# Grouped convolution on sixteen 32x32 tiles of TensorE, read from x where it lies

**Trace summary.** How to read it: one execution, slowest core, us unless ns; L and a number is a source line. 1 busy time by engine, 2 the same in 40 slices (tenths; PEclk the granted TensorE clock), 3 DMA queues, 4 the chain that set the end, 5 groups by cost and what they waited for, 6 DMA issues and landing times. The chain is left out here.

```text
span 2575.3 us, 63837 instructions
## 1 busy us (share of the span) xinstructions
PE 2034.6 (79%) x24134; PEld 1222.4 (47%) x24134; DVE 1765.8 (69%) x3549; ACT 1322.1 (51%) x2849; POOL 1072.2 (42%) x1400
## 2 busy tenths in 40 slices
PE   5588878887888888866788106999998389999996
PEld 4466656655665566545677102444443133333332
DVE  5588888888888888943455794666676445665653
ACT  6577767766776777633455432444443034333330
POOL 0488878887888888820000222222220031111100
PEclk8799999999999999967899557999999689999997
DMA  8200002200320032035444772244443323444434
GB/s 250 67 22 22 22 20 69 72 22 20 81 59 22 21 81 60 20 91 169 171 174 174 303 312 102 63 139 143 135 133 116 106 79 100 127 116 122 134 90 108
DMA packets 316088, 266.18 MB, mean 103 GB/s; under 512 B 198800, under 2 KB 291600, under 8 KB 314640
## 3 DMA queue, kind: packets, MB, share of 16 engines
q1 hardware_dynamic: 315792, 262.17, 32.7%
HBM read 104.48 MB, written 100.66 MB: 80 GB/s over the span
## 5 line engine op out<-in xcount | busy, mean ns | idle before, releaser
L1300 POOL TENSOR_SCALAR l_x<-l_x,l_scale,l_shift 128x384 f32<-128x384 f32 x192 | 156.3, 814 | 599.7 <-PE banks L1527 599.7
L436 POOL TENSOR_TENSOR at_prob<-at_prob,at_inv 128x512 f32<-128x512 f32 x288 | 294.5, 1044 | 107.5 <-DVE at_inv L581 105.0
L505 ACT ACTIVATE at_prob<-at_prob 128x512 f32<-128x512 f32 x288 | 182.0, 632 | 270.3 <-DVE at_prob L571 270.3
L1490 PE MATMUL banks<-l_a,l_taps 128*32 128x384 f32 x3456 | 310.6, 490 | 8.4 <-ACT l_r L1350 8.4
L1505 PE MATMUL banks<-l_above,l_taps 128*32 128x384 f32 x1728 | 307.0, 488 | 3.5 <-ACT l_above L1364 1.8
L1505 PE MATMUL banks<-l_below,l_taps 128*32 128x384 f32 x1728 | 305.7, 488 | 0.0
L1360 ACT ACTIVATE l_above<-l_below 96x384 f32<-96x384 f32 x144 | 75.5, 525 | 416.4 <-DVE l_below L1433 416.4
L1433 DVE SCALAR_TENSOR_TENSOR l_below<-banks,l_b,l_old 128x384 f32<-128x384 f32 x144 | 88.9, 618 | 218.4 <-PE banks L1505 188.5
L1419 DVE COPY l_old<-l_a 32x384 f32<-32x384 f32 x576 | 208.5, 362 | 26.1 <-ACT l_a L1337 14.9
L415 POOL TENSOR_TENSOR at_turn<-at_turn,at_tables 128x256 f32<-128x256 f32 x292 | 219.5, 774 | 1.0 <-ACT at_turn L476 1.0
L568 DVE TENSOR_REDUCE at_top<-banks 128x8 f32<-128x512 f32 x240 | 163.7, 682 | 74.0 <-PE banks L652 73.4
(11 more groups left out here) (163 smaller groups left out, 4747.4 us busy)
## 6 DMA issues: line engine op xcount, KB each, us to landing
l_x<-x_mid SPq DMA_DIRECT2D x48, 768.0 KB, 4.1
l_rows<-l_r SPq DMA_DIRECT2D x768, 48.0 KB, 2.0
c_raw<-x_rows SPq DMA_DIRECT2D x32, 768.0 KB
at_k_bd<-at_k SPq DMA_DIRECT2D x1168, 16.0 KB, 1.8
load_raw<-in_x SPq DMA_DIRECT2D x36, 512.0 KB, 4.5
x_rows<-x_res SPq DMA_DIRECT2D x24, 768.0 KB, 4.7
y<-c_y SPq DMA_DIRECT2D x32, 576.0 KB
bn_y<-y SPq DMA_DIRECT2D x8, 2304.0 KB, 13.8
```

The costliest lines, as they stand in the source:

```text
L436: nc.gpsimd.tensor_tensor(prob[i][p][:, :, :], prob[i][p][:, :, :], inv[i][p][:, :].unsqueeze(2).broadcast_to([P, HEADS, WIN]), ALU.mult). ...
L505: nc.scalar.activation(prob[j % 2][p][:, :, :], prob[j % 2][p][:, :, :], ACT.Exp).then_inc(s["exped"], 1)
L1490: last = nc.tensor.matmul(grid(acc(k)[block_rows(c), :]), e[:, dy + 1, dx, :], a[:, k % A_RING, rows_, dx:dx + SIDE], start=(dy, dx) == TA ...
```

**Starting point.**

| | before |
|---|---|
| median of 3 runs | 2578.72 us (2578.7 to 2581.68) |
| the profiled execution, its time | 2577.2 us |
| the profiled execution, its span | 2575.3 us |
| PE busy, share of the span | 2034.6 us, 79% |
| DVE busy, share | 1765.8 us, 69% |
| ACT busy, share | 1322.1 us, 51% |
| POOL busy, share | 1072.2 us, 42% |
| mean granted clock of TensorE | 0.922 |
| DMA, bytes moved and mean rate | 266.18 MB, 103 GB/s |

**Task.**

```python
def _L1_conv_ref(x, w, b, gamma, beta):          # w is (3, 3, 4, 128)
    C_IN, C_OUT, GROUPS, K = (128, 128, 32, 3)
    y = jax.lax.conv_general_dilated(x, w, window_strides=(1, 1), padding='SAME',
        dimension_numbers=('NHWC', 'HWIO', 'NHWC'), feature_group_count=GROUPS) + b
    mean = jnp.mean(y, axis=(0, 1, 2))
    var = jnp.var(y, axis=(0, 1, 2))
    y = (y - mean) * jax.lax.rsqrt(var + EPS) * gamma + beta
    return jax.nn.relu(y)
...
x = x + _L0_conv_ref(_gn(x), ...)
x = x + _L1_conv_ref(_gn(x), ...)     # _gn: group norm without scale and shift, groups of 4 channels
x = x + _L2_conv_ref(_gn(x), ...)
x = x + _L3_conv_ref(_gn(x), ...)
```

**Patch.** x_rows, its copies and its loads are gone. GpSimd adds minus the mean to x in place, 1,536 columns at a time, and the batch norm takes it off again when it adds y. The convolution reads x where it lies: for each group of 16 image rows, nine taps are each applied by sixteen float32 matmuls, on 32x32 tiles of the array. The row tile is a quarter of the channels, the column tile 4 of the 16 image rows; each row tile has a PSUM bank of its own, and two sets of four banks take turns. The high and low parts are gone. The weights of a tap are a 32x32 block, in which only the blocks of 4 channels on its diagonal are not zero. y has the layout of x. The diff, cut to its core:

```diff
                 spread(n + 2, j % 2)
-                at = row.r * ROW_STEPS + j - ROW_STEPS
-                if row.b and at >= 0 and at % 2 == 0 and at // 2 < ROW_COPIES:
-                    sp.wait_ge(s["added"], TILES * row.b + 1)
-                    to, source = row_copy(sh, x_rows, row.b - 1, at // 2)
-                    sp.dma_start(to, source).then_inc(s["gathered"], 16)
 
             all_steps(sp, prologue, step, lambda row: None)
-            sp.wait_ge(s["gathered"], 16 * ROW_COPIES * (B - 1))
...
+C1_T = 4
+C1_ROWS = C1_T * TR
+C1_SPAN = C1_T * TILE
+C1_GROUPS = IMG // C1_SPAN
+QUARTER = P // 4
+Y_RING = 3
...
-            def load(u):
-                if u >= units:
-                    return
-                b, cb = where(u)
-                if u >= 2:
-                    sp.wait_ge(s["lo"], 2 * (u - 1))
-                if u == (B - 1) * BLOCKS_C:
-                    sp.wait_ge(s["gathered"], 16 * ROW_COPIES)
-                sp.dma_start(raw[:, u % 2, :, :].rearrange("p g c -> p (g c)"),
-                             x_rows[b, :, CB * cb:CB * (cb + 1)].rearrange("r c g x -> r c (g x)"))\
-                    .then_inc(x_in[u % 2], 16)
-
-            for u in range(3):
-                load(u)
-            for u in range(units):
-                load(u + 3)
-                if u < ROW_COPIES:
-                    to, source = row_copy(sh, x_rows, B - 1, u)
-                    sp.dma_start(to, source).then_inc(s["gathered"], 16)
...
+            for g in range(groups):
+                for r in range(4):
+                    sp.wait_ge(s["y_kept"], 4 * g + r + 1)
+                    sp.dma_start(y_dram[quarter(r), g * C1_SPAN:(g + 1) * C1_SPAN].rearrange("j (c n) -> c j n", c=C1_T),
+                                 y[:, g % Y_RING, r, :]).then_inc(y_out[g % Y_RING], 16)
...
+            for g in range(groups):
+                b = g // C1_GROUPS
+                at = sh.x[:, g * C1_SPAN:(g + 1) * C1_SPAN]
+                nc.gpsimd.tensor_scalar(at, at, sh.gshift[:, b:b + 1], None, ALU.add).then_inc(s["centred"], 1)
...
-                nc.scalar.activation(ring_hi[:, h % C1_RING, :, 1:1 + SIDE],
-                                     raw[:, u % 2, h % 2 * HALF:(h % 2 + 1) * HALF, :], ACT.Identity,
-                                     bias=minus[:, column(u)]).then_inc(s["hi"], 1)
...
+            for g in range(groups):
+                b = g // C1_GROUPS
+                if g >= Y_RING:
+                    act.wait_ge(y_out[g % Y_RING], 64 * (g // Y_RING))
+                    act.wait_ge(s["counted"], 4 * (g - Y_RING + 1))
+                for r in range(4):
+                    act.wait_ge(s["conv"], 4 * g + r + 1)
+                    nc.scalar.activation(y[:, g % Y_RING, r, :], sh.bank[4 * (g % 2) + r][:, 0:TILE], ACT.Identity,
+                                         scale=scale[:, r * B + b:r * B + b + 1], bias=bias[:, r:r + 1])\
+                        .then_inc(s["y_kept"], 1)
...
-                nc.vector.scalar_tensor_tensor(
-                    ring_lo[:, h % C1_RING, :, 1:1 + SIDE], raw[:, u % 2, h % 2 * HALF:(h % 2 + 1) * HALF, :],
-                    minus[:, column(u)], as_f32(ring_hi[:, h % C1_RING, :, 1:1 + SIDE]),
-                    ALU.add, ALU.subtract).then_inc(s["lo"], 1)
...
+            for g in range(groups):
+                for r in range(4):
+                    dve.wait_ge(s["y_kept"], 4 * g + r + 1)
+                    at = (r * groups + g) * 6
+                    nc.vector.bn_stats(sh.stats[:, at:at + 6], y[:, g % Y_RING, r, :]).then_inc(s["counted"], 1)
...
-                for dx in range(3):
-                    at = (slice(None), h % C1_RING, slice(t % 2 * 4, t % 2 * 4 + 4), slice(dx, dx + SIDE))
-                    last = split_product(nc, out, w_hi[:, cb, dx, :], w_lo[:, cb, dx, :], ring_hi[at], ring_lo[at],
-                                         start=dx == 0, stop=dx == 2)
-                last.then_inc(s["conv"], 1)
...
+            taps = [(0, 0)] + [(dy, dx) for dy in (0, -1, 1) for dx in (-1, 0, 1) if dy or dx]
+            for g in range(groups):
+                b, at = g // C1_GROUPS, g % C1_GROUPS
+                image = sh.x[:, b * IMG:(b + 1) * IMG].rearrange("p (r c) -> p r c", c=SIDE)
+                pe.wait_ge(s["centred"], g + 1 if at == C1_GROUPS - 1 else g + 2)
+                if g == 1:
+                    pe.wait_ge(s["tables"], 1)
+                if g >= 2:
+                    pe.wait_ge(s["y_kept"], 4 * (g - 1))
+                for n, (dy, dx) in enumerate(taps):
+                    c0, c1 = max(0, -dx), SIDE - max(0, dx)
+                    for r in range(4):
+                        for c in range(C1_T):
+                            top = C1_ROWS * at + TR * c
+                            r0, r1 = max(0, -dy - top), TR - max(0, top + TR + dy - SIDE)
+                            out = sh.bank[4 * (g % 2) + r][quarter(c), 0:TILE].rearrange("p (r c) -> p r c", c=SIDE)
+                            last = nc.tensor.matmul(
+                                out[:, r0:r1, c0:c1], w[quarter(r), dy + 1, dx + 1, :],
+                                image[quarter(r), top + r0 + dy:top + r1 + dy, c0 + dx:c1 + dx], start=n == 0,
+                                stop=n == len(taps) - 1, skip_group_check=True)
+                        if n == len(taps) - 1:
+                            last.then_inc(s["conv"], 1)
...
+APPLY_N = IMG // 2
+APPLY_PARTS = 6
...
+        def x_of(n):
+            return sh.x[:, n * part:(n + 1) * part]
+
+        def y_of(n):
+            return y[:, n // APPLY_PARTS % 2, n % APPLY_PARTS * part:(n % APPLY_PARTS + 1) * part]
+
+        def minus_mean(n):
+            b = n // (2 * APPLY_PARTS)
+            return sh.gshift[:, b:b + 1]
...
-                    sp.dma_start(y[:, m % 3], y_dram[m // 2, :, :, g:g + APPLY_G, :]).then_inc(y_in[m % 3], 16)
...
+                load(m + 2)
+                at = slice(m * APPLY_N, (m + 1) * APPLY_N)
                 sp.dma_start(x_dram[:, at], sh.x[:, at]).then_inc(s["stored"], 16)
-                load(m + 3)
             sp.wait_ge(s["stored"], 16 * halves)
...
+                    nc.gpsimd.tensor_scalar(x_of(n), x_of(n), minus_mean(n), None, ALU.subtract)\
+                        .then_inc(s["uncentred"], 1)
                     pool.wait_ge(s["relu"], n + 1)
-                    nc.gpsimd.tensor_tensor(rows_of(n), rows_of(n), y[:, n // FIT % 3, n % FIT, :, :], ALU.add)\
-                        .then_inc(s["by_pool"], 1)
+                    pool.wait_ge(s["uncentred"], n // 3 + 1)
+                    nc.gpsimd.tensor_tensor(x_of(n), x_of(n), y_of(n), ALU.add).then_inc(s["by_pool"], 1)
...
-                    nc.vector.tensor_tensor(rows_of(n), rows_of(n), y[:, n // FIT % 3, n % FIT, :, :], ALU.add)\
+                    nc.vector.scalar_tensor_tensor(x_of(n), y_of(n), minus_mean(n), x_of(n), ALU.subtract, ALU.add)\
...
-        y = nc.dram_tensor("y", [images, P, FIT, GROUPS, SIDE], F32, kind="Internal").ap()
-        x_rows = nc.dram_tensor("x_rows", [images, SPAN, P, GROUPS, SIDE], F32, kind="Internal").ap()
+        y = nc.dram_tensor("y", [P, sh.tokens], F32, kind="Internal").ap()
```

More of the change, by code:

```diff
@@ L43 @@
 C_ID, C_GAVG = 0, 128
-C_SAME, C_OWN, C_END = 256, 352, 592
+C_SAME, C_OWN, C_END = 256, 384, 608
 T_CQ, T_SQ, T_CK, T_SK, T_LIM, T_END = 0, 64, 128, 192, 256, 320
@@ L54, in constants @@
     out[:, C_GAVG:C_GAVG + P] = (c[:, None] // 4 == c[None] // 4) * 0.25
-    rows, own = np.arange(OUT_P), np.arange(2 * P - CB)
-    out[:OUT_P, C_SAME:C_SAME + OUT_P] = (rows[:, None] % CB == rows[None] % CB) / np.float32(FIT)
-    out[:OUT_P, C_OWN:C_END] = (rows[:, None] % CB == own[None] - (P - CB)) / np.float32(FIT)
+    own = np.arange(2 * P - QUARTER)
+    out[:, C_SAME:C_SAME + P] = (c[:, None] % QUARTER == c[None] % QUARTER) / np.float32(4)
+    out[:, C_OWN:C_END] = (c[:, None] % QUARTER == own[None] - (P - QUARTER)) / np.float32(4)
     return out
@@ L301, in tile_before, with attention_stage @@
         return self.b * TILES + (self.r - 1) * 4 + 1 + i
-def attention_stage(sh, w_dram, b_dram, tables_dram, x_rows):
+def attention_stage(sh, w_dram, b_dram, tables_dram):
     nc, B = sh.nc, sh.images
@@ L338, in attention_stage @@
             "normed", "turned", "copied", "pv", "o_buf", "projected", "added",
-            "counted", "gathered")}
+            "counted")}
         kbd_in = [sh.sem(f"at_kbd_in{i}") for i in range(2)]
@@ L712, in _ @@
             all_steps(pe, prologue, step, tail)
[L721 to L745, removed]
@@ L748, in conv1_stage @@
-def conv1_stage(sh, w_dram, b_dram, x_rows, y_dram):
+C1_T = 4
[4 more added lines that the diff above has]
+Y_RING = 3
+def conv1_stage(sh, w_dram, b_dram, y_dram):
     nc, B = sh.nc, sh.images
-    units = B * BLOCKS_C
-    halves, tiles = 2 * units, 4 * units
-    w_cols = BLOCKS_C * 3 * OUT_P
+    groups = B * C1_GROUPS
     with ExitStack() as ctx:
[L756 to L767, removed]
```

(179 more changed lines are left out.)

30 lines of the change are left out of this document (6 added, 24 removed).

**Forecast.** The convolution was taken as bound partly by TensorE, partly by the stream of x in and y out. From 2579 us, 128 for the convolution and 5 for layout were subtracted: 2446, forecast as 2445 us, range 2410 to 2505.

**After the run.** Run time went down by 3.4%.

| | before | after |
|---|---|---|
| median | 2578.71 us of 4 runs (2572.16 to 2581.68) | 2491.34 us of 4 runs (2485.67 to 2492.66) |
| ratio to before | | 0.966, 95% interval 0.9637 to 0.9684 |
| profiled execution, its span | 2575.3 us | 2489.0 us |
| DMA bytes moved | 266.18 MB | 215.51 MB |

What follows compares the result with a forecast made beforehand.

Steps and rivals of the forecast that it cites:

- the x stream: Convolution before: x rows in and y out partly bound it; 31.9 us of TensorE idle ended by y's eviction, sharing the loads' queue.
- The two slower cases: Convolution: row tiles don't overlap for small loads; four at once gives about 2,910 us, eight roughly 2,600; slower at 0.08.
- The attention: Attention stage: counted as gaining nothing from the change.
- sixteen tiles at 23 ns a record: Convolution matmuls: 6,912 records on sixteen overlapping tiles, about 22 ns each, taken as 23 ns: 159 us.
- Issue: TensorE in the convolution: issue allows the forecast pace, since 32 short records took 0.65 us, 20 ns each.
- the y stores: Convolution after the change: listed among what is left, with no time given.
- GpSimd's pass over 1,536 columns: Centring x: about 3.2 us a group; TensorE starts after two, some 6.5 us into the stage, near 1130 us.
- The slow clock at their start: Start of the convolution's matmuls: some 6 us added to the 159 us, ending near 1297 us.
- the new layout of y: Contiguous layout of y: 5 us gained, beside 128 us from the convolution.

**Why the prediction was right in its direction and its range, and too hopeful by 46 us.**

**The main cause.** The change took away a stream of transfers that held TensorE up; it did not make TensorE's own work shorter. Before, each unit of x was read back from DRAM while y was stored and the last image copied, 168 GB/s on one queue, and the 1152 matmuls took 285.6 us although each needs 177 ns, 204 us in all. With the old matmuls kept and only that stream cut to a small part, the convolution took 207.7 us and the kernel 2501.06 us. The changed kernel takes 203.7 us and 2491.34 us. So 78 of the 82 us gained in the convolution come with the stream's removal alone, and trading three float32r passes on 96 columns of the array for float32 on sixteen tiles was close to even.

**What held.** The forecast was 2445 us, between 2410 and 2505 us, with faster at 0.90; it came out at 2491.34 us. The stage named was the right one, and the x stream was named as one of its two limits. The sixteen tiles do overlap: a record lasts 491 ns on average and a new one starts every 29.5 ns (203.7 us / 6912), so some 17 are under way by the profile's modelled ends. The two slower cases, four tiles at once (about 2,910 us) and eight (about 2,600 us), did not come about. The attention gained nothing that can be seen from losing its copies, as was said. But the forecast put the gain down to TensorE's own work, 159 us on sixteen tiles, without saying how much of the 286 us before was waiting for the stream. That work takes 204 us as it did before, and the gain came almost wholly from the other limit, so that the time fell within the range is in part luck.

**The step that failed: sixteen tiles at 23 ns a record, 159 us for 6,912 records.** They took 29.5 ns each, 203.7 us, and that is nearly all of the difference. It has two parts.
- The fetch of instructions, about 20 us. The new convolution has 13,824 TensorE instructions, and every 256 of them the weight loads stopped for 0.6 to 1.1 us. With the centre tap in place of all nine, the same number of records took 202.0 us unrolled and 182.2 us with eight of the nine passes as a hardware loop, so that 12 blocks of 16 KB were fetched in place of 54; those gaps went. Issue had been judged by 32 short matmuls at 20 ns each, too short a burst to cross the end of a block often.
- What remains is 26 ns a record, in the loop and between two fetch gaps of the unrolled form alike. Sixteen tiles would give some 21 ns by the stacks' rate, where four tiles get through 240 records of 384 columns in 20 us, 83 ns each. It is not slower columns: the two records of a call start 344 ns apart on their tile with 384 columns and 184 to 187 ns apart with 192, so 384 columns take about 320 ns. It is not a fixed pace of issue at 26 ns either: with half the columns the records came every 18.7 ns. And it is not the order of the tiles: with the two inner loops exchanged the matmuls took 202.9 us. Of the 0.84 us in which each tile does one call of two records, some 0.2 us are left without columns, mostly between one call and the next; which part of the engine that is stays open.

**A term that was missing: the y stores.** The forecast listed them among what is left and gave them no price. They run at 101 GB/s at most here: with half the columns in each matmul, a group's buffer came free only every 7.85 us, and 24 groups are 188 us. The first eviction of the changed kernel comes at 1142.7 us, so by this estimate the batch norm could not have begun before about 1331 us, whatever TensorE did, and a convolution that ended near 1297 us, as forecast, would have left it waiting for the stores. With half the columns that is what happened: the last matmul started at 1298.2 us, the batch norm began at 1329.3 us, and that one execution took 2472.7 us, not 2445. In the changed kernel this limit lies just behind TensorE's: with the second half of the stores cut to a sixteenth TensorE's pace stayed the same, and only the wait ahead of the batch norm fell, from 11.9 to 4.6 us.

**Smaller terms.** GpSimd's pass over 1,536 columns was put at 3.2 us from one of 384 columns and took 4.17 us, so the two passes ahead of the first matmul took 8.3 us in place of 6.5; the matmuls began at 1133.6 and not near 1130 us. The slow clock at their start was counted at 6 us; it lasted 4.3 us (granted clock 0.50 until 1137.9 us), in which 100 records started; at the later 29.5 ns each they would have taken 1.4 us less. The batch norm and what follows took 2.5 us less, where 5 were counted for the new layout of y; with the old layout and only the x stream cut they took 1140.5 us, against 1142.3 before and 1139.8 after, so a gain from the layout isn't shown.

**What to carry to other kernels.**

Before a matmul is rearranged, divide its stage by what keeps the engine: 1152 records at 177 ns were 204 of 286 us, so the rest was to be had by taking transfers away, in whatever form the matmuls stayed. Price every stream that is left, since the next limit can lie close behind (188 us of y stores behind 204 us of matmuls). And where one large matmul becomes many small ones, count the instructions too: at 128 pairs in 3.8 us TensorE met the end of each 16 KB block of them with a gap, and a loop short enough to be fetched once took that away.

**What the runs showed of the hardware that had not been expected.**

- Unrolled 32x32 matmuls outrun TensorE's instruction stream: gaps of 0.57 to 1.11 us every 256 instructions, 54 fetches of 16 KB in the convolution; as a loop 12 fetches, no such gaps, and 20 us less from the first to the last matmul. Cutting the data stores from 96 to 15 GB/s did not shorten the unrolled form.
- Sixteen tiles with 384 columns took 26 ns a record with no fetch gaps, with 192 columns in a loop 18.7 ns; halving the work took off 28%, not half. The columns themselves kept their pace (344 and 184 to 187 ns between the two records of a call on one tile). In the loop some 0.25 us pass without a weight load at each turn, which costs nothing at 384 columns (0.84 us for 32 records with and without the branch).
- Stores of 192 KB in rows of 1.5 KB on one queue stayed at 101 GB/s with the DMA engines 0.27 busy (92 GB/s with the two inner loops exchanged, TensorE already idle), while the batch norm's transfers of 2,304 KB reach 427 GB/s. No run shows what holds them there.
